# Dispatched rows turned by transposing DMAs, and the low halves moved to VectorE

**Profiler page.** One profiled execution on the slowest core, in us unless ns is written; L12 is line 12 of the kernel. 1 busy time (PEld: TensorE's weight loads), 2 busy tenths in 40 slices (PEclk: granted clock), 3 DMA queues, 4 the chain that ended last, 5 costly groups with the idle time before them and its releaser, 6 DMA issues. The chain is left out here.

```text
span 527.8 us, 11891 instructions
## 1 busy us (share of the span) xinstructions
PE 460.2 (87%) x4603; PEld 343.7 (65%) x4610; DVE 385.0 (73%) x873; ACT 279.1 (53%) x612; POOL 233.3 (44%) x301
## 2 busy tenths in 40 slices
PE   3967788998899999898989998897857999999984
PEld 3435455446677777787777776685635777777763
DVE  4459944876678888787986785785547588887793
ACT  2676567775355666645646454455215355566540
POOL 3266230111423222524553254523337277787774
PEclk9997699999999999999998999898868899999999
DMA  8991002930350000000070001000103656677632
GB/s 281 265 333 19 1 1 70 357 119 1 114 167 2 1 2 2 2 1 2 14 229 2 1 2 42 23 1 7 43 1 114 212 126 154 174 200 201 178 45 31
DMA packets 37721, 46.76 MB, mean 89 GB/s; under 512 B 7584, under 2 KB 33056, under 8 KB 37472
## 3 DMA queue, kind: packets, MB, share of 16 engines
q1 hardware_dynamic: 32912, 40.82, 24.3%
q0 software_dynamic: 4224, 4.79, 5.9%
q10 hardware_dynamic: 528, 0.38, 0.3%
HBM read 40.14 MB, written 8.55 MB: 92 GB/s over the span
## 5 line engine op out<-in xcount | busy, mean ns | idle before, releaser
L560 POOL TENSOR_TENSOR lw<-lw 128x512 f32<-128x512 f32 x48 | 60.7, 1268 | 114.6 <-DVE lw L1172 114.0
L868 ACT ACTIVATE lw<-psum,nmax 128x256 f32<-128x256 f32 x128 | 59.2, 469 | 19.8 <-DVE nmax L1225 19.8
L1718 PE MATMUL psum<-lp 128*128 128x256 f16 x576 | 68.4, 273 | 0.0
L1230 DVE TENSOR_TENSOR lw<-psum,lw 128x512 f16<-128x512 f32 x64 | 43.8, 684 | 30.1 <-ACT lw L875 30.0
L875 ACT ACTIVATE lw<-psum 128x512 f16<-128x512 f32 x64 | 38.2, 597 | 50.6 <-PE psum L1818 50.6
L664 POOL TENSOR_TENSOR lw<-lw 128x320 f16<-128x320 f32 x60 | 48.6, 826 | 23.8 <-DVE lw L1448 20.9
L1718 PEld LDWEIGHTS psum<-lp 128*128 128x128 f16 x576 | 54.1, 98 | 6.5 <-issue 0.5
L1981 PE MATMUL psum<-lw,se 128*128 128x320 f16 x384 | 55.6, 303 | 1.5 <-issue 0.8
L950 ACT ACTIVATE lw<-psum,b1w 128x320 f16<-128x320 f32 x64 | 33.7, 527 | 41.5 <-PE psum L1981 40.7
L1818 PE MATMUL psum<-identf,lw 128*128 128x128 f32 x256 | 41.6, 286 | 13.7 <-DVE lw L1230 12.1
L1994 PE MATMUL psum<-se,lw 128*128 128x256 f16 x384 | 47.1, 283 | 4.1 <-POOL lw L664 4.1
(11 more groups left out here) (245 smaller groups left out, 984.8 us busy)
## 6 DMA issues: line engine op xcount, KB each, us to landing
se<-in_w SPq DMA_DIRECT2D x16, 1024.0 KB
dispatch<-in_empty SPq DMA_DIRECT2D x4, 662.5 KB, 9.6
lw<-dispatch SPq DMA_DIRECT2D x8, 265.0 KB
lp<-in_Wq SPq DMA_DIRECT2D x2, 1024.0 KB, 9.6
se<-in_WoT SPq DMA_DIRECT2D x1, 2048.0 KB, 12.2
lp<-in_w_kc_q SPq DMA_DIRECT2D x2, 768.0 KB, 9.9
x_sb<-in_x SPq DMA_DIRECT2D x2, 512.0 KB, 6.4
se<-in_gate_wT SPq DMA_DIRECT2D x1, 1024.0 KB, 9.3
```

The costliest lines, as they stand in the source:

```text
L560: nc.gpsimd.tensor_tensor(rope[:, c % QT, :], t1[:, c % 2, :], t2[:, c % 2, :], ALU.add)\
L868: A_(e_sb[:, n % 2, st * S:(st + 1) * S], bank[3 + n % 2][:, st * S:(st + 1) * S], ACT.Exp, bias=nmax[:, n % 2, st:st + 1], accum_out=esum ...
L1230: V.tensor_tensor(at[1][:, n % 2, :], bank[5][:, :], at[0][:, n % 2, :], ALU.subtract).then_inc(v_at, 1)
L1718: ins = M(tile_bank(c)[:, half * S:(half + 1) * S], m1[w][:, kc, half, col:col + P], (yth, ytl)[a][:, kc, b * S:(b + 1) * S], start=(n == ...
```

**Old kernel.**

| | before |
|---|---|
| time, median of 3 runs | 531.68 us (530.94 to 534.23) |
| profiled execution, its own time | 529.59 us |
| its span | 527.8 us, mean granted clock 0.953 |
| busy over the span: PE / DVE / ACT / POOL | 460.2 / 385.0 / 279.1 / 233.3 us |
| busy from 430 to 450 us: PE / DVE / ACT / POOL | 20.00 / 16.01 / 11.24 / 14.74 us, granted clock 1.00, DMA share 0.75 |
| busy from 470 to 490 us: PE / DVE / ACT / POOL | 19.85 / 16.74 / 11.24 / 16.59 us, granted clock 1.00, DMA share 0.64 |
| busy from 390 to 410 us: PE / DVE / ACT / POOL | 16.13 / 15.35 / 8.79 / 11.68 us, granted clock 0.76, DMA share 0.25 |

**Computes.**

```python
gates = softmax(x_flat @ gating_w)                      # 1024 tokens, 8 experts
topk_w, topk_idx = top_k(gates, 2)
norm_w = topk_w / (sum(topk_w) + 1e-8)
# each token goes to a slot of its two experts, 320 slots per expert; later ones drop
buf = zeros((8, 320, 256)).at[flat_e, pos_scatter].set(x_flat[flat_t], mode='drop')
h = maximum(einsum('ecd,edh->ech', buf, w1) + b1[:, None, :], 0.0)     # 256 -> 1024
out_e = einsum('ech,ehd->ecd', h, w2) + b2[:, None, :]                 # 1024 -> 256
out_flat = zeros_like(x_flat).at[flat_t].add(gathered * w_eff[:, None])
```

**Change tried.** The rows of experts 1 to 7 are read from `dispatch` by four transposing DMAs each (high and low half, two column blocks; 320 rows of 128 fp16 each), straight into one of two `bufT`. TensorE's turning and the two copies go. Of the dispatched rows only the metadata (9 words a slot) are still loaded as they lie, by three DMAs behind the four. In SyncE's program an expert's rows and metadata are asked for behind the weights of the same expert; before, `dispatched(e + 2)` stood ahead of `weights(e + 2)`. In all experts VectorE makes all low halves of the hidden tiles; for the odd tiles ScalarE writes the fp32 tile also, and VectorE no longer does. GpSimd is left with adding rows to the output.

```diff
-RW = 2 * D + 2 * (1 + NE)
+META = 1 + NE
+RW = 2 * D + 32
...
+ENDS = tuple(range(NE))
...
-        slots_w = w3([2 * 3 * RW // 2])
-        slots = slots_w.bitcast(F16).rearrange("p (r i c) -> p r i c", r=2, i=3)
+        slots_w = w3([64])[:, 0:2 * 3 * META]
         slots_u = slots_w.bitcast(U32).rearrange("p (r i c) -> p r i c", r=2, i=3)
-        slots_tok = slots_u[:, :, :, D]
-        slots_wt = slots_w.rearrange("p (r i c) -> p r i c", r=2, i=3)[:, :, :, D + 1:D + 1 + NE]
-        bufT = w3([2, KC * CAP], F16)
+        slots_tok = slots_u[:, :, :, 0]
+        slots_wt = slots_w.rearrange("p (r i c) -> p r i c", r=2, i=3)[:, :, :, 1:1 + NE]
+        bufT1 = w3([2, KC * CAP], F16)
+        w3([6 * 256 - KC * CAP])
+        bufT0 = w3([2, KC * CAP], F16)
+        bufT = [bufT0, bufT1]
...
+        def halves(n):
+
+            return ends_below(n // MH) * (MH // 2) + n % MH // 2 + 1
+
+        def tiles_made(n):
+
+            return n + 1 + ends_below(n // MH) * (MH // 2) + (n % MH // 2 if n // MH in ENDS else 0)
+
         def low_done(eng, n):
 
-            m = n - (NE - 1) * MH
-            if m < 0:
-                eng.wait_ge(g_h, n + 1)
-            elif m % 2 == 0:
-                eng.wait_ge(g_h, (NE - 1) * MH + m // 2 + 1)
+            if n // MH not in ENDS:
+                eng.wait_ge(g_h, n - ends_below(n // MH) * MH + 1)
+            elif n % 2 == 0:
+                eng.wait_ge(v_hl, halves(n))
             else:
-                eng.wait_ge(v_hl, m // 2 + 1)
+                eng.wait_ge(v_h, n + 1)
+
+        def tile_taken(eng, n):
+
+            if n // MH in ENDS and n % 2 == 1:
+                eng.wait_ge(a_h, tiles_made(n) + 1)
+            else:
+                eng.wait_ge(v_h, n + 1)
...
-                    sp.wait_ge(p_bT, 2 * (e - 1))
+                    sp.wait_ge(p_h, MH * (e - 1))
+                    sp.wait_ge(d_rows, 64 * (e - 1))
+                if e >= 1:
+                    for part in range(2):
+                        for kc in range(KC):
+                            col = part * D + kc * P
+                            sp.dma_start_transpose(bufT[e % 2][:, part, kc * CAP:(kc + 1) * CAP],
+                                                   buf_h[e * CAP:(e + 1) * CAP, col:col + P]).then_inc(d_rows, 16)
+                if e >= 2:
                     sp.wait_ge(v_meta, e - 1)
-                sp.dma_start(slots_u[:, e % 2, 0:2, :], buf_d[e * CAP:e * CAP + 2 * P, :].rearrange("(a p) c -> p a c", p=P))\
+                sp.dma_start(slots_u[:, e % 2, 0:2, :],
+                             buf_d[e * CAP:e * CAP + 2 * P, D:D + META].rearrange("(a p) c -> p a c", p=P))\
                     .then_inc(d_slot[e % 2], 16)
-                sp.dma_start(slots_u[0:W3, e % 2, 2, :], buf_d[e * CAP + 2 * P:(e + 1) * CAP, :]).then_inc(d_slot[e % 2], 16)
-                sp.dma_start(slots_u[W3:2 * W3, e % 2, 2, D:D + 1 + NE], buf_d[e * CAP + 2 * P:(e + 1) * CAP, D:D + 1 + NE])\
-                    .then_inc(d_slot[e % 2], 16)
+                for j in range(2):
+                    sp.dma_start(slots_u[j * W3:(j + 1) * W3, e % 2, 2, :], buf_d[e * CAP + 2 * P:(e + 1) * CAP, D:D + META])\
+                        .then_inc(d_slot[e % 2], 16)
...
             for e in range(NE):
                 if e + 2 < NE:
+                    weights(e + 2)
                     dispatched(e + 2)
-                    weights(e + 2)
...
-            for e in range(NE - 1):
-                for m in range(MH):
-                    hidden_low(e * MH + m)
+            for e in range(NE):
+                if e not in ENDS:
+                    for m in range(MH):
+                        hidden_low(e * MH + m)
...
+                    if e in ENDS and m % 2 == 1:
+                        if n >= NHR:
+                            low_done(act, n - NHR)
+                        A_(hr[:, n % NHR, :], bank[2 + n % 3][:, 0:CAP], ACT.Relu, bias=b1w[:, n:n + 1]).then_inc(a_h, 1)
                 if e + 1 < NE:
                     for q in range(4):
                         split_high(4 * (e + 1) + q)
-                if e == 0:
-                    rows_high(1)
...
                 for m in range(MH):
                     n = e * MH + m
-                    dve.wait_ge(a_h, n + 1)
+                    if e in ENDS and m % 2 == 1:
+                        dve.wait_ge(a_h, tiles_made(n) + 1)
+                        V.tensor_tensor(hs[1][:, m, :], hr[:, n % NHR, :], hs[0][:, m, :], ALU.subtract).then_inc(v_h, 1)
+                        continue
+                    dve.wait_ge(a_h, tiles_made(n))
                     if n >= NHR:
                         low_done(dve, n - NHR)
                     V.tensor_scalar(hr[:, n % NHR, :], bank[2 + n % 3][:, 0:CAP], b1w[:, n:n + 1], 0.0, ALU.add, ALU.max)\
                         .then_inc(v_h, 1)
-                    if e == NE - 1 and m % 2 == 1:
+                    if e in ENDS:
                         dve.wait_ge(v_h, n + 1)
                         V.tensor_tensor(hs[1][:, m, :], hr[:, n % NHR, :], hs[0][:, m, :], ALU.subtract).then_inc(v_hl, 1)
                 if e >= 1 and e + 1 < NE:
-                    rows_low(e + 1)
                     slot_meta(e + 1)
...
-            def turn_rows(e):
-
-                pe.wait_ge(d_slot[e % 2], 48 * (e // 2 + 1))
-                pe.wait_ge(a_bT, e)
-                pe.wait_ge(v_bT, e)
-                for part in range(2):
-                    o = bank[part][:, :].bitcast(F16)
-                    for kc in range(KC):
-                        for i in range(3):
-                            w = min(P, CAP - P * i)
-                            ins = TR(o[:, kc * CAP + i * P:kc * CAP + i * P + w],
-                                     slots[0:w, e % 2, i, part * D + kc * P:part * D + (kc + 1) * P], ident16[0:w, 0:w])
-                    ins.then_inc(p_bT, 1)
...
             for e in range(NE):
-                pe.wait_ge(a_bT, e + 1)
+                if e == 0:
+                    pe.wait_ge(s_bT, 2)
+                else:
+                    pe.wait_ge(d_rows, 64 * e)
                 pe.wait_ge(v_we, 4 * (e + 1))
                 for m in range(MH):
                     n = e * MH + m
                     if n >= 3:
-                        pe.wait_ge(v_h, n - 2)
+                        tile_taken(pe, n - 3)
                     k = 0
                     for a, w in PASSES:
-                        if m == 0 and a == 1:
-                            pe.wait_ge(v_bT, e + 1)
                         for kc in range(KC):
                             ins = M(bank[2 + n % 3][:, 0:CAP], we[0][w][:, e % 2, kc * EH + m * P:kc * EH + (m + 1) * P],
-                                    bufT[:, a, kc * CAP:(kc + 1) * CAP], start=(k == 0), stop=(k == 5))
+                                    bufT[e % 2][:, a, kc * CAP:(kc + 1) * CAP], start=(k == 0), stop=(k == 5))
                             k += 1
                     ins.then_inc(p_h, 1)
-                if e >= 1 and e + 1 < NE:
-                    turn_rows(e + 1)
...
```

More of the change, by code:

```diff
@@ L256, in program @@
         buf_d = nc.dram_tensor("dispatch", (SLOTS + P, RW // 2), U32).ap()
+        buf_h = buf_d.bitcast(F16)
         x_v = A["x"].rearrange("b (h p) d -> p (b h) d", p=P)
@@ L303, in program @@
         a_we, v_we = sem("a_we"), sem("v_we")
-        p_bT, a_bT, v_bT = sem("p_bT"), sem("a_bT"), sem("v_bT")
+        p_bT, s_bT, d_rows = sem("p_bT"), sem("s_bT"), sem("d_rows")
         v_hl = sem("v_hl")
@@ L351, in pair_of, with ends_below @@
             return slice(TPB * b, TPB * b + TPB)
-        def low_done(eng, n):
-            m = n - (NE - 1) * MH
-            if m < 0:
-                eng.wait_ge(g_h, n + 1)
-            elif m % 2 == 0:
-                eng.wait_ge(g_h, (NE - 1) * MH + m // 2 + 1)
-            else:
-                eng.wait_ge(v_hl, m // 2 + 1)
+        def ends_below(e):
+            return len([x for x in ENDS if x < e])
+        def halves(n):
+            return ends_below(n // MH) * (MH // 2) + n % MH // 2 + 1
+        def tiles_made(n):
+            return n + 1 + ends_below(n // MH) * (MH // 2) + (n % MH // 2 if n // MH in ENDS else 0)
+        def low_done(eng, n):
+            if n // MH not in ENDS:
+                eng.wait_ge(g_h, n - ends_below(n // MH) * MH + 1)
+            elif n % 2 == 0:
+                eng.wait_ge(v_hl, halves(n))
+            else:
+                eng.wait_ge(v_h, n + 1)
[4 more added lines that the diff above has]
+                eng.wait_ge(v_h, n + 1)
         block = ctx.enter_context(nc.Block())
@@ L671, in _ @@
                         add_rows(e - 1, i)
-            for i in range(3):
-                add_rows(NE - 2, i)
-                hidden_low((NE - 1) * MH + 2 * i)
-            hidden_low((NE - 1) * MH + 6)
             for i in range(3):
@@ L931, in _ @@
             route_exp(B - 1)
[L933 to L938, removed]
-                    for kc in range(KC):
```

(21 more changed lines are left out.)

**Estimate beforehand.** Two loops of nearly one length bind, TensorE's and the weights'. Six rounds of 14.1 + 4.5 us, 112 us from weights 2 near 407 us, plus some 21 us of tail end near 540 us: 543 us, 8 in 10 from 523 to 566.

**After the run.** Change in run time: +3.1%.

| | before | after |
|---|---|---|
| time, median of 10 runs each | 529.48 us (524.9 to 534.23) | 545.24 us (540.81 to 550.78) |
| ratio | | 1.0306, 95% interval 1.0252 to 1.0360 |
| profiled execution: span, mean granted clock | 527.8 us, 0.953 | 542.9 us, 0.945 |
| PE / DVE / ACT / POOL busy | 460.2 / 385.0 / 279.1 / 233.3 us | 451.8 / 387.0 / 285.3 / 182.4 us |

The change made the kernel 3.1% slower. TensorE lost 8.4 us of work and GpSimd 50.9 us, and neither came off the span.

The account below looks back on a forecast made before the run.

Parts of the forecast that it names:

- Slower, by a wait moved into the weights' loop, 543 us: Ahead of VectorE's split: metadata behind weights and transposing DMAs are waited for; 543 us, slower by over 1% at 0.60.
- Round of about 14.1 + 4.5 = 18.6 us: Weights' loop: each of six rounds takes about 14.1 us plus 4.5 us of waiting for metadata, 112 us in all.
- X: Weights' loop: time from the weights' landing to the metadata's, taken as 4 to 5 us.
- Expert 0 gives some 4 us back: Expert 0: freed from GpSimd's 7.73 us chain of low halves, with VectorE making them, some 4 us come back.
- The predicted 407 us for that mark: Start of the six rounds: weights 2 are asked for near 407 us.
- TensorE's 9 us of turning: TensorE: its turning of rows goes away, 1.31 us an expert, 9 us over seven.
- X bounded by packets and bytes: SyncE's queue: an expert's rows take 5.2 us by packets, about 1 us by bytes; metadata up to 1.6 us.
- The way to the other side, transposes at the rate of bytes: Transposing DMAs run at bytes' rate, metadata land under 2 us after weights, about 523 us; faster by over 1% 0.27.

**Why the prediction was right, and where its steps were off.**

The main cause of the slower kernel is the place of the metadata: asked for behind 2 MB of weights and four transposing DMAs of the same expert, they are waited for by VectorE ahead of the very split that releases the next weights. VectorE waited 23.7 us for them in six rounds, none before, and the round (from one asking for weights to the next) grew from 15.64 to 18.93 us, 19.7 us in six. With only the order of rows and weights put back the round was 16.03 us; with only the metadata moved ahead of the transposes it was 16.75 us, and the kernel took 532.42 us instead of 545.24 us. With the low halves moved but the rows' path and order left as they were, the kernel took 527.42 us against 528.76 us before the change: no loss. A second cause overlaps with the first, GpSimd's output adds running beside the weights' DMA: with these alone held back the round was 16.76 us.

- *Slower, by a wait moved into the weights' loop, 543 us.* Right: 545.24 us, and the wait is there. The nearness of the number is in part luck, since terms of the sum were off in both directions.
- *Round of about 14.1 + 4.5 = 18.6 us.* Here 14.1 us stood for the weights' landing and the work behind it, and 4.5 us for X, the time from the weights' landing to the metadata's. Measured 18.93 us, but both terms were off and nearly cancel. X was about 3.5 us: 13.64 us from asking to the copy, less the 10.2 us after which ScalarE's split started on average. And those 10.2 us were 8.6 us in the prediction, which read them from the shortest of six rounds; in the kernel before they were already 9.9 us on average, in rounds of 15.64 us.
- *What the prediction did not see: the adds.* It counted GpSimd's relief only as a gain. Freed from its subtractions GpSimd issued its output adds about 1 us after the weights were asked for, where before the change they came 9 to 10 us after it (weights at 429.65 and 445.30 us, adds at 439.45 and 454.25 us). Giving the low halves back to GpSimd, or only holding the adds back, brought the metadata 2.2 to 2.3 us forward and the round to 16.72 and 16.76 us; ScalarE's split, which needs the weights alone, started 8.7 instead of 10.2 us after the asking. So the adds slow the weights, and this is part of the 3.3 us a round. It does not add to what the metadata's place is worth: moving the metadata ahead of the transposes and holding the adds back each take back 2.2 us of the 3.3 alone, and no run did both. The Trainium skill, in DMA: Bandwidth & Descriptors under "Issuing engines are not separate DMA queues", says that DMAs started by SyncE, ScalarE or GpSimd run on the same 16 DMA engines and interleave. By that rule the trace agrees: the weights landed later with the adds beside them, by the 1.5 us just given.
- *Expert 0 gives some 4 us back.* This term failed outright. From the last scatter to the asking for weights 2 it was 13.22 us before and 12.58 us after, 0.64 us. With the low halves moved and TensorE turning, it was 11.18 us, so the relief was worth 2.0 us at most in these executions. The predicted 407 us for that mark was met at 407.17 us only because this execution's last scatter was 3.7 us earlier than the other's.
- *TensorE's 9 us of turning.* Taken away (busy time fell 8.4 us), and worth nothing, as the prediction's sum had it. With a round of 18.93 us TensorE stood idle for 2.4 to 5.9 us ahead of each hidden stage. Even with the order of rows and weights put back the round was 16.03 us, against 16.04 us with TensorE turning and only the low halves moved, so the weights' loop hides it.
- *X bounded by packets and bytes, about 1 to 6.8 us with the metadata's packets, and taken as 4 to 5 us.* The measured 3.5 us lie inside, but the bounds priced only the DMA engines. SyncE's own time for issuing was not in them: four transposing DMAs behind the weights took it 5.7 to 8.0 us, so the metadata were asked for only 6.7 to 9.0 us after the weights. Nor was the cost in the turning: plain DMAs of the same bytes took back only 1.1 us a round.
- *The way to the other side, transposes at the rate of bytes.* It was not open: with rows of 256 B and the metadata in that place the kernel took 537.14 us even without transposing. The same page of the Trainium skill, under "Latency and other measured facts", gives 261 GB/s for transposing DMAs of one kernel with a non-contiguous middle dimension; an estimate from that figure is 1.3 us for the 327,680 B of an expert. Here SyncE alone spent at least 5.0 us on issuing the four, at most 66 GB/s, even when they came more than 6 us after the last weights were asked for, and the measurement decides.

**What to carry to other kernels.**

Before a load is moved behind another one in a queue, ask which wait in the consumer's program order it will meet, and whether that wait releases the load it now stands behind; here a table of 9 words a slot held each round up by 2.2 to 5.7 us. Give what is read first its own place ahead of what is large, and place transfers by when they are needed, the first of a series by itself: of the kernels with transposing DMAs the order that gave the shortest round (16.03 us) was the one with the worst start (19.48 us). And when an engine is relieved, look at the transfers it issues: they will start earlier, and what they then run beside may be on the critical path.

**What the runs showed of the hardware that was not expected.**

With no weights asked for in the 6 us before, a transposing DMA of 320 x 128 fp16 mostly took SyncE 1.25 us to issue (5.0 to 6.0 us for four). Four right behind 2 MB of weights took it 5.7 to 8.0 us, and a single one up to 3.85 us. Plain DMAs of the same size were held up as well: 3.53 us for four with no weights ahead, 3.9 to 6.7 us behind them. What holds the issuing engine is not shown.

TensorE's granted clock fell after the new gaps. The windows of the hidden stages' matmuls alone, in the kernel after (stretch, PE and PEld busy, clock, DMA share, GB/s):

```profile
426.57:436.07 9.50, 9.50 (x48) 5.74 (x48) 0.70 0.93 268
445.14:453.50 8.36, 8.36 (x48) 5.22 (x48) 0.80 0.88 270
...
502.49:509.17 6.68, 6.68 (x48) 4.56 (x48) 1.00 0.77 269
```

The same 48 matmuls took 9.50 us at 0.70 of the full 2.4 GHz and 6.68 us at 1.00; a mean between the two levels means that part of the stretch ran at 1.2 GHz. The first followed 5.85 us of idle TensorE, the second 2.37 us, the last 3.83 us, so the length of the gap alone does not say which comes. In the rounds it cost nothing, as VectorE was done with the hidden tiles 2.2 to 5.7 us before the metadata came.
